# Zero products ahead of the first lookup, clears on GpSimd, and a new order of first loads in a recommendation tower

## What was changed

Sixteen products of a cleared buffer are put on TensorE ahead of the first lookup, into a bank that the second lookup later starts anew. The two large clears go from VectorE to GpSimd, ahead of the gathers, with a semaphore each. The first ids and the row numbers are issued by ScalarE instead of the sync engine, and three later loads stand one or two tables further back. In the second pair the third lookup writes to the third transpose bank, and no longer waits for a copy of earlier sums.

```diff
         def lookup_bank(k):
-            return x_bank[k % 2] if k < K1H else g_bank[0]
+        def lookup_sums(s, k):
+            if k == 2 and isinstance(s, int) and s == 1:
+                return t_bank[2][:, 0:PAIR // TILE, :].rearrange("d f p -> d (f p)")
+            return (x_bank[k % 2] if k < K1H else g_bank[0])[:, 0:PAIR]
...
             sp.dma_start(index[:, 0:1, :], ids_gather[:, 0:1, :]).then_inc(index_loaded[0], 16)
-            load_ids(0, 0)
-            sp.dma_start(row_idx[0:KROWS, :], row_index).then_inc(row_idx_loaded, 16)
             load_ids(0, 1)
...
                 load_table(k)
-                if k in (1, 3):
-                    load_ids(0, (k + 3) // 2)
-                if k == 2:
+                if k in (2, 3):
+                    load_ids(0, k)
+                if k == 4:
                     sp.dma_start(index[:, 1:, :], ids_gather[:, 1:, :]).then_inc(index_loaded[1], 16)
...
         def _(pool):
+            pool.memset(z[:, :, :, :, :], 0.0).then_inc(z_cleared, 1)
+            pool.memset(features[:, :, :, FEATURES:SLOT_PITCH], 0.0).then_inc(slots_cleared, 1)
...
         def _(dve):
-            dve.memset(features[:, :, :, FEATURES:SLOT_PITCH], 0.0).then_inc(cleared, 1)
-            dve.memset(z[:, :, :, :, :], 0.0).then_inc(cleared, 1)
-            dve.memset(ones[:, :], 1.0).then_inc(cleared, 1)
+            dve.memset(ones[:, :], 1.0).then_inc(ones_ready, 1)
...
         def _(act):
+            first_ids = ids_onehot[0:1, 0:PAIR * ID_PARTS[0][1]]
+            act.dma_start(ids[:, 0:PAIR * ID_PARTS[0][1]], first_ids.broadcast_to([128, PAIR * ID_PARTS[0][1]])
+                          ).then_inc(ids_loaded[0], 16)
+            act.dma_start(row_idx[0:KROWS, :], row_index).then_inc(row_idx_loaded, 16)
...
-                elif k >= 2:
+                elif k >= 2 and not (k == 2 and isinstance(s, int) and s == 1):
                     pe.wait_ge(lookup_copied, lookups_before(s) + k - 1)
...
-            pe.wait_ge(cleared, 3)
+            pe.wait_ge(z_cleared, 1)
+            for _ in range(WARM_UP):    # WARM_UP = 16
+                pe.matmul(x_bank[1][:, 0:PAIR], z[:, 1, 0, :, :], z[:, 0, :, :, :], start=True, stop=True)
+            pe.wait_ge(slots_cleared, 1)
+            pe.wait_ge(ones_ready, 1)
             fill_features(0, True)
```

More of the change, by code:

```diff
@@ L55 @@
 EARLY = 2
+WARM_UP = 16
 NEIGHBOURS = FEATURES - 1
@@ L191, in staged_hi @@
             return t_bank[bank_of[n] - 2][0:KROWS, 0:kt, :]
-        def lookup_bank(k):
-            return x_bank[k % 2] if k < K1H else g_bank[0]
+        def lookup_sums(s, k):
+            if k == 2 and isinstance(s, int) and s == 1:
+                return t_bank[2][:, 0:PAIR // TILE, :].rearrange("d f p -> d (f p)")
+            return (x_bank[k % 2] if k < K1H else g_bank[0])[:, 0:PAIR]
         def transpose_banks(s, u):
@@ L214, in build @@
         tail_weights_loaded = sem("tail_weights_loaded")
-        cleared = sem("cleared")
+        z_cleared = sem("z_cleared")
+        slots_cleared = sem("slots_cleared")
+        ones_ready = sem("ones_ready")
         w1d_ready = sem("w1d_ready")
@@ L558, in copy_lookup @@
                 act.wait_ge(lookup_done, lookups_before(s) + k + 1)
-                act.activation(slot(1 + NGATHER + k if k < K1H else NGATHER), in_order(lookup_bank(k)[:, 0:PAIR]),
+                act.activation(slot(1 + NGATHER + k if k < K1H else NGATHER), in_order(lookup_sums(s, k)),
                                ACT.Copy).then_inc(lookup_copied, 1)
@@ L633, in look_up @@
                     for part, table in enumerate((table_hi[k], table_lo[k])):
-                        last_mm = pe.matmul(lookup_bank(k)[:, 0:PAIR], table[0:KROWS, kt, :],
+                        last_mm = pe.matmul(lookup_sums(s, k), table[0:KROWS, kt, :],
                                             onehot[k % ONEHOT_SLOTS][0:KROWS, kt, :],
```

## What the kernel has to compute

```python
e = jnp.stack([tbl_0[ids[:, 0]], ..., tbl_25[ids[:, 25]]], axis=1)
combined = jnp.concatenate([dense_output[:, None, :], e], axis=1)
interactions = jnp.einsum('bfd,bgd->bfg', combined, combined)
iu, ju = jnp.triu_indices(27, k=1)
z = jnp.concatenate([dense_output, interactions[:, iu, ju]], axis=1)
h = jnp.concatenate([z, r_dense_output], axis=1)
h = jnp.maximum(h @ W_top1 + b_top1, 0.0)
h = jnp.maximum(h @ W_top2 + b_top2, 0.0)
y = h @ W_top3
```

## The kernel as it stood

| | |
|---|---|
| time, median of 3 runs | 367.11 us |
| time of the profiled execution | 367.22 us |
| its span | 365.4 us |
| TensorE matmul busy | 340.7 us (93%) |
| VectorE busy | 247.6 us (68%) |
| GpSimd busy | 256.4 us (70%) |
| ScalarE busy | 185.4 us (51%) |
| chain that ended last | PE 79%, DVE 12%, issue 6%, DMA 1%, ACT 1% |

### One profiled run, no edit

The page is one execution under the profiler, slowest core; times in us unless marked ns, Lnnn a source line. Parts: engine busy times, 40 slices in busy tenths (PEclk is TensorE's granted clock), DMA queues, the critical chain, the costliest instruction groups (busy, mean ns, idle before and its releaser), DMA issues.

```text
span 365.4 us, 9868 instructions
## 1 busy us (share of the span) xinstructions
PE 340.7 (93%) x4058; PEld 318.7 (87%) x4058; DVE 247.6 (68%) x245; ACT 185.4 (51%) x383; POOL 256.4 (70%) x276
## 2 busy tenths in 40 slices
PE   0597798999999999999999999999999999999997
PEld 0586698998899988998899988998899988998886
DVE  7799988939589294956669294956669294963130
ACT  1798657345634445444643545444643545344553
POOL 5777777777777777777777777777777777777020
DMA  5992653331242412432233411432133411411110
GB/s 184 368 341 80 196 161 87 90 122 56 57 115 61 129 53 61 121 112 65 59 91 86 129 50 51 128 97 77 53 92 84 124 56 50 107 57 52 43 25 0
DMA packets 21365, 36.27 MB, mean 99 GB/s; under 512 B 6856, under 2 KB 13466, under 8 KB 21338
## 3 DMA queue, kind: packets, MB, share of 16 engines
q0 software_dynamic: 8704, 17.62, 16.9%
q1 hardware_dynamic: 12634, 18.27, 15.9%
HBM read 32.72 MB, written 0.01 MB: 90 GB/s over the span
## 4 chain that ended last, share of the span: by engine, by line
PE 79%; DVE 12%; issue 6%; DMA 1%; ACT 1%; SPq 0%; DVEq 0%
PE x_bank L634 31%; PE g_bank L676 15%; PE x_bank L707 10%; DVE onehot L427 9%; PE t_bank L650 7%; PE x_bank L722 7%; PE x_bank L695 4%; DVE table_lo L415 3%; DMA ids<-ids_onehot 1%; PE g_bank L634 1%; PE t_bank L722 1%; PE x_bank L728 1%; DVE blocks L441 1%; PE g_bank L707 1%; ACT blocks L523 0%
## 5 line engine op out<-in xcount | busy, mean ns | idle before, releaser
L387 POOL DMA_INDIRECT rows<-tbl,index x268 | 253.8, 947 | 83.6 <-issue 79.5
L427 DVE TENSOR_TENSOR onehot<-ids,row_number 128x2048 fp32r<-128x2048 int16 (+1 forms) x74 | 178.8, 2469 | 17.0 <-PE x_bank L634 16.7
L634 PE MATMUL x_bank<-onehot,table_hi 128*128 128x256 f32 x624 | 157.4, 292 | 19.8 <-DVE table_lo L415 13.5
L634 PE MATMUL x_bank<-onehot,table_lo 128*128 128x256 f32 x624 | 153.7, 286 | 0.0
L634 PEld LDWEIGHTS x_bank<-onehot,table_hi 128*128 128x128 f32 x624 | 121.5, 195 | 24.1 <-issue 23.3
L634 PEld LDWEIGHTS x_bank<-onehot,table_lo 128*128 128x128 f32 x624 | 121.9, 195 | 0.0
L559 ACT ACTIVATE features<-x_bank 128x256 f32<-128x256 f32 x72 | 45.7, 635 | 86.3 <-PE x_bank L634 81.5
L441 DVE COPY blocks<-g_bank 26x208 f32<-26x208 f32 x128 | 46.6, 364 | 56.3 <-PE g_bank L676 44.7
L676 PEld LDWEIGHTS g_bank<-features 128*58 128x58 f32 x2048 | 57.6, 133 | 9.3 <-issue 4.3
L676 PE MATMUL g_bank<-features 128*58 128x52 f32 x2048 | 61.3, 217 | 2.6 <-ACT features L511 1.5
L523 ACT ACTIVATE blocks<-g_bank 26x208 f32<-26x208 f32 x128 | 43.2, 337 | 24.2 <-PE g_bank L676 21.0
(11 more groups left out here) (42 smaller groups left out, 108.0 us busy)
## 6 DMA issues: line engine op xcount, KB each, us to landing
rows<-tbl,index POOLq DMA_INDIRECT x268
table_raw<-tbl SPq DMA_DIRECT2D x6, 512.0 KB, 12.5
table_raw<-tbl SPq DMA_DIRECT2D x4, 640.0 KB, 12.8
ids<-ids_onehot SPq DMA_DIRECT2D x8, 256.0 KB, 3.7
ids<-ids_onehot SPq DMA_DIRECT2D x8, 192.0 KB, 3.4
ids<-ids_onehot SPq DMA_DIRECT2D x8, 128.0 KB
dense_feature<-dense_t SPq DMA_DIRECT2D x8, 128.0 KB, 2.7
dense<-dense_t SPq DMA_DIRECT2D x8, 128.0 KB, 2.4
```

What stands on the lines that cost most here:

```text
L387: pool.indirect_dma_start(out=rows[u][:, n, :], out_offset=None, in_=tables[GATHER_FIELDS[n]], in_offset=bass.IndirectOffsetOnAxis(ap=inde ...
L427: dve.tensor_tensor(onehot[k % ONEHOT_SLOTS][0:KROWS, :, :], ids[0:KROWS, PAIR * k:PAIR * (k + 1)].unsqueeze(1).broadcast_to([KROWS, KTS[k ...
L634: last_mm = pe.matmul(lookup_bank(k)[:, 0:PAIR], table[0:KROWS, kt, :], onehot[k % ONEHOT_SLOTS][0:KROWS, kt, :], start=kt + part == 0, st ...
```

## Measured

Slower: a run takes 0.67% more time than it did.

The kernel became slower: 369.91 us (median of 6 runs, 369.6 to 370.07) against 367.12 us for the kernel before, measured beside it. The ratio is 1.0067, with a 95% interval of 1.0057 to 1.0078. The forecast was 363.7 us.

A forecast was written before the change was run, and what follows sets the result against it. VectorE was taken to bound the first 46 us, TensorE almost all the rest. 367.1 us less 2.4 us at the fourth one-hot and 1.0 us for the other bank gave 363.7 us, range 362.3 to 365.8 us.

The forecast's parts named there:

- The first one-hot was to start 0.4 us sooner: At VectorE's start: first one-hot begins about 0.4 us sooner, as another engine issues ids and row numbers.
- The products of zeros were to take 2.22 us off the first lookup: First lookup, on TensorE: 2.22 us less than its 4.62 us, if zero products bring the full rate before it.
- They were to end near 12.5 us: TensorE before the first lookup: sixteen zero products start near 2.2 us and end just before the first table is split.
- the fourth one-hot, where the forecast was 2.4 us sooner: VectorE's gapless chain, begun at 18.24 us before the change: starts near 15.9 us, counted as minus 2.4 us.
- The other bank was to gain 1.0 us: Wait of 1.5 us at 59.5 us for copied lookup sums goes; 1.0 us counted, as later copies are not earlier.
- The tables were to come sooner: At the start: first tables asked for 1 us sooner, closing most of VectorE's 1.32 us wait for the third table.
- The gathers' lead was to absorb the clears on GpSimd: GpSimd: clearing delays the gathers by one or two microseconds, which their lead should absorb.
- The way to a slower kernel that the prediction named: Slow GpSimd clear and half-rate zero products hold TensorE until about 19 us; total about 369.5 us; chance of slower 0.06.

## Looking back

### Why the prediction was wrong

The main cause: the row numbers, a load of 9 KB without which VectorE can't make a one-hot, were moved from the sync engine's queue, where they stood ahead of the tables, to ScalarE's queue. There they were issued sooner (1.19 us against 1.67 us), but took 5.7 us to land instead of 2.6 us, and the first one-hot began at 7.13 us instead of 4.50 us. VectorE's work sets the pace of the first 46 us, so the delay passes to the end. With the row numbers alone put back on the sync engine the kernel took 367.02 us instead of 369.91 us; with only the issue of first ids and row numbers moved to ScalarE in the kernel before, it took 369.03 us against 367.04 us. When the tables were held back until the row numbers were in, these landed after 3.4 us on the same ScalarE queue. So in the main it is the bulk loads in flight on the other queue that delay them, and not the queue.

The Trainium skill, "DMA: Bandwidth & Descriptors", section "Issuing engines are not separate DMA queues", says that loads issued by different engines run on the same 16 DMA engines and interleave. The three landing times above agree with it; how the engines share out packets is not shown by any run here.

Point by point:

- **The first one-hot was to start 0.4 us sooner, as another engine issues its inputs: this step failed.** It counted the issue and left the time from issue to landing as it was, 2.6 us. That time came from a queue on which the load stood ahead of the tables. Measured: 5.7 us to landing, and the one-hot 2.63 us later.
- **The products of zeros were to take 2.22 us off the first lookup: the mechanism was right, the gap was missed.** They did bring TensorE to the full rate, and a product cost 0.43 us there. They were to end near 12.5 us, just before the first table is split. But they ended at 10.74 us, and the lookup started only at 16.02 us, 2.49 us later than in the kernel before, as the one-hots were late. After 5.28 us of idleness the granted clock was 0.50, the level of 1.2 GHz, and the lookup took 4.11 us: a gain of 0.51 us. With 28 products, which close the gap, it took 2.41 us. Of the 2.63 us, 0.14 us were caught up ahead of the lookup; less the 0.51 us, 1.98 us are left at the fourth one-hot, where the forecast was 2.4 us sooner. The Trainium skill, "TensorE: Matmul & The Clock Gate", section "Part 1: The HAM clock gate", has the two levels of 1.2 and 2.4 GHz and an idle array falling back to the lower; the trace agrees, with 0.50 after the gap.
- **Not foreseen, and put at nothing in the sum: the stop of TensorE near 50 us.** The changed kernel loses 1.16 us in it, and none is seen in the kernel before. Without the products there was none either, and the time was 368.97 us; with 28 products it came 24 matmul instructions earlier, just what twelve more products add, at two each. So it stands at a fixed place of TensorE's program. It comes at the end of the loads of the layers' weights (the DMA engines' busy share reads 1.12 from 48 to 50 us and 0.60 from 50 to 52 us). Four kernels stop: the changed one, and those with the row numbers put back, with 28 products and with the tables held back. In these a packet of 0.02 MB on an instruction queue begins near 49.65, 47.30, 47.90 and 45.95 us, and TensorE goes on at 52.13, 49.73, 50.55 and 48.39 us, some 2.4 to 2.6 us later each time. In the kernel before (48.15 us) and in the one without the products (49.80 us) such a packet begins too, and nothing stops; their programs are 32 matmul instructions shorter up to there. That the stop is the load of the next stretch of program, held up by the weights, is inferred from this and not shown by itself; the profile names no releaser. The Trainium skill, "Runtime: NRT & Kernel Launch", section "Instruction fetch mechanics", has instructions come by DMA in blocks of 16 KiB, mostly hidden; the page of the profile agrees on the size, with 21 packets of 0.34 MB in all on one of the two instruction queues, but here crossing one was not hidden, if that is what the stop is.
- **The other bank was to gain 1.0 us: right in direction, too large.** By the copy of blocks in the second pair at 84.28 us against 81.82 us, the delay has gone from 1.98 + 1.16 = 3.14 us down to 2.46 us, so it gained 0.68 us. The kernel without the products, and the one with the row numbers put back, gain 0.68 us over the same stretch; the one with the issue moved alone, which keeps the old bank, gains nothing. The wait for copied sums fell from 1.5 us to 0.3 us, but then VectorE's one-hots came up as the next limit.
- **The tables were to come sooner: true, and of little use.** The first table was rounded at 8.35 us instead of 9.08 us. With row numbers in time and no zero products the fourth one-hot started at 18.14 us instead of 18.24 us, because the first lookup, at 4.62 us as slow as before, and not the third table, then ended the wait.
- **The gathers' lead was to absorb the clears on GpSimd: held.** GpSimd cleared the two buffers in 0.74 us and 1.39 us, the gathers began 1.1 us later, and no wait of TensorE for them shows. The way to a slower kernel that the prediction named, slow clears ahead of the products, didn't happen; that its 369.5 us lies near the measured 369.91 us is chance.

The sum by the traces: +1.98 us at the fourth one-hot, +1.16 us for the stop, -0.68 us for the bank, which is +2.46 us. The copies of blocks that this goes by, before and after:

```profile
81.82 1.53 DVE L441 COPY blocks<-g_bank 26x208 f32<-26x208 f32 x4 [5.80 <-PE g_bank L676]
```

```profile
84.28 1.53 DVE L446 COPY blocks<-g_bank 26x208 f32<-26x208 f32 x4 [5.80 <-PE g_bank L685]
```

Another 0.31 us comes by the end of the span, where the last ScalarE instruction starts 366.39 - 363.62 = 2.77 us later. It comes up in the last pair, where VectorE begins its copies 0.42 us after its release instead of 0.04 us. All six kernels with the changed VectorE program have the 0.42 us there, and the one with the issue moved alone, which keeps the old program, has 0.04 us; why wasn't tried, and stays open. With the row numbers put back and the products left out, what remains of the change took 366.69 us against 367.04 us, an interval that includes no change (0.9984 to 1.0003).

### What to carry to other kernels

Before a small load that everything waits for is given to another engine's queue, look at what will be in flight when it runs: on the old queue it may have been protected by standing ahead of the bulk loads. An earlier issue is not an earlier landing. Products that bring TensorE to its full rate pay only when they run close up to the work itself: here a gap of 5.28 us cost most of the gain. They also lengthen its program, which here brought a stop, probably for code, of 1.16 us as the weights were loaded.

### What the runs showed of the hardware

- A load of 9 KB landed in 2.6 to 3.1 us ahead of the tables on one queue, in 3.4 us on ScalarE's queue with the tables held back, and in 5.3 to 5.7 us on ScalarE's queue beside table loads on the other.
- Products of zeros raise and hold TensorE's clock: behind 28 of them without a gap the first lookup took 2.41 us instead of 4.62 us. With the row numbers put back on the sync engine, a gap of 2.2 us lost the full rate in the profiled execution, while four of ten runs had a mean granted clock of 1.000 and were about 1 us faster. With the tables held back, a gap of 3.0 us kept it (one run). A gap of 5.28 us lost it.
- In the four kernels with products of zeros TensorE stood still for 0.94 to 2.16 us near 50 us, at a fixed count of its instructions, and went on some 2.4 to 2.6 us after an instruction packet had begun; the profile names nothing that it waits for.
- Where TensorE had run nothing before, the records give a granted clock of 1.00 although the first lookup took 4.62 us for what later took 2.40 us; the lengths of the matmuls, not the record, show the level at the start.
